# Gate matmuls of one image behind the last projection, and wide matmuls between merging groups

### What is the reference?

```python
# attention
h = h + attn(layernorm(h))         # 8 heads of 64, softmax(100 * score * scale), @ W_proj + b_proj
# feed-forward of x = layernorm(h), per image b
gh = relu(einsum('bsd,hd->bsh', x, gfc1_w) + gfc1_b)
g = (einsum('bsh,eh->bse', gh, gfc2_w) + gfc2_b).mean(axis=1)
W1m = W1 + einsum('be,efd->bfd', g, tv_W1)
W2m = W2 + einsum('be,edf->bdf', g, tv_W2)
hid = relu(einsum('bsd,bfd->bsf', x, W1m) + b1m[:, None, :])
out = einsum('bsf,bdf->bsd', hid, W2m) + b2m[:, None, :]
h = h + layernorm(x + out) * lng + lnb
```

### What does the change do?

Three things change in TensorE's order, with the matching order on ScalarE.

1. The four gate chunks of image 2 leave the end of image 2's unit, where they stood ahead of image 3's attention. Three of them now stand right behind image 3's projection, ahead of the turning of its rows, and the fourth behind that turning. The fourth uses PSUM bank 1 in place of 5. ScalarE sums two chunks ahead of the square root of image 3's second normalisation, the third behind that root, and the fourth behind the copies of the turned rows.
2. The matmuls on the identity at the end of the first phase are 8 in place of 6.
3. At the start of the second phase the eight matmuls on the identity go; the small matmul that spreads the gates moves behind the first merging group; one matmul on the identity of 512 columns stands behind each of the merging groups 1 to 6 of chunk 0 (groups are counted from 0; its bank is that of group 7, which comes last).

```diff
-        GATE_BANKS = [2, 3, 4, 5]
+
+        def gate_banks(i, p):
+            return [2, 3, 4, 1] if 2 * i + p + 2 == B else [2, 3, 4, 5]
...
-                    pe.wait_ge(gate_done[1 - p], DC * i + DC * (1 + p))
+                    if 2 * i + p + 1 < B:
+                        pe.wait_ge(gate_done[1 - p], DC * i + DC * (1 + p))
+                    else:
+                        pe.wait_ge(x2T_low[1 - p], NT * i + NT)
...
-                def gates(i, p, j=None):
+                def gates(i, p, j=None, chunks=range(DC)):
 
                     pe.wait_ge(x2T_low[p], NT * i + NT)
...
-                    for m in range(DC):
-                        columns_out(ps[:, GATE_BANKS[m], 0:SE], wg, p, m).then_inc(gate_mm[p], 1)
+                    if 2 * i + p + 1 == B:
+
+                        pe.wait_ge(gate_done[1 - p], DC * i + 2 * DC - 1)
+                    for m in chunks:
+                        columns_out(ps[:, gate_banks(i, p)[m], 0:SE], wg, p, m).then_inc(gate_mm[p], 1)
...
                     project(i, p)
                     if has_next:
                         values(j, o)
+                    else:
+                        gates(i, o, chunks=range(DC - 1))
                     turn_rows(i, p, x2_ready, x2T_mm, proj_banks(i, p))
                     if has_next:
                         squares(j, o)
+                    else:
+                        gates(i, o, chunks=(DC - 1,))
...
-                    gates(i, p, j if has_next else None)
+                    if has_second or not has_next:
+                        gates(i, p, j if has_next else None)
...
-                keep_warm(6)
+                keep_warm(8)
...
# ScalarE
                         turned_queries(j, o, range(HP2))
+                    if not has_next:
+                        gate_sums(i, o, range(DC - 2))
                     root_of_variance(i, p, var2, std2)
+                    if not has_next:
+                        gate_sums(i, o, (DC - 2,))
                     high_part(i, p, x2T_mm, x2T_high, proj_banks(i, p))
...
-                    gate_sums(i, p)
+                    if not has_next:
+                        gate_sums(i, o, (DC - 1,))
+                    if has_second or not has_next:
+                        gate_sums(i, p)
...
# second phase, TensorE
-                for _ in range(WARMING):
-                    pe.matmul(ps[:, 0, :], ident_r[:], tok_sample, start=True, stop=True)
-                spread_gates()
                 for k in range(units(0)):
                     merge(0, k)
+                    if k == 0:
+                        spread_gates()
+                    elif k < units(0) - 1:
+
+                        pe.matmul(ps[:, units(0) - 1, :], ident_r[:], tok_sample, start=True, stop=True)
                 hidden_units(0, 0)
```

More of the change, by code:

```diff
@@ L624, in attend, with gate_sums @@
                     high_of_pair(HP2 - 1)
-                def gate_sums(i, p):
-                    for m in range(DC):
+                def gate_sums(i, p, chunks=range(DC)):
+                    for m in chunks:
                         act.wait_ge(gate_mm[p], DC * i + m + 1)
-                        bank = ps[:, GATE_BANKS[m], 0:S]
+                        bank = ps[:, gate_banks(i, p)[m], 0:S]
                         nc.scalar.activation(bank, bank, ACT.Relu, bias=gate_bias[:, m:m + 1],
@@ L1097, in spread_gates @@
                               start=True, stop=True).then_inc(mix_mm, 1)
-                WARMING = 8
                 tok_sample = ident_r[:].unsqueeze(1).to_broadcast([P, 4, P])
```

### What did one profiled run look like?

How to read it: one execution, slowest core, us unless ns; L and a number is a source line. 1 busy time by engine, 2 the same in 40 slices (tenths; PEclk the granted TensorE clock), 3 DMA queues, 4 the chain that set the end, 5 groups by cost and what they waited for, 6 DMA issues and landing times.

```text
span 734.1 us, 13110 instructions; the slowest of 8 cores (726.6 to 734.1 us)
## 1 busy us (share of the span) xinstructions
PE 677.1 (92%) x4736; PEld 620.3 (84%) x4736; DVE 503.9 (69%) x929; ACT 451.9 (62%) x1071; POOL 335.7 (46%) x261
## 2 busy tenths in 40 slices
PE   3788999999999997899999999999999999999980
PEld 2466877887887885799999999999999999999970
DVE  2477475468347536234778998889988899888767
ACT  2362760664286263213777878878788787887561
POOL 0321402212020200202867778787787877878315
PEclk9797999999999899655999999999999999999995
DMA  8900003100200250171856655766556665575103
GB/s 212 272 7 1 0 1 90 46 1 1 100 1 1 87 203 0 33 270 52 296 170 237 218 174 164 243 236 217 178 166 238 235 215 175 168 256 166 52 12 122
DMA packets 25218, 97.54 MB, mean 133 GB/s; under 512 B 3250, under 2 KB 3378, under 8 KB 21826
## 3 DMA queue, kind: packets, MB, share of 16 engines
q1 hardware_dynamic: 25154, 96.71, 40.3%
HBM read 89.98 MB, written 6.72 MB: 132 GB/s over the span
## 4 chain that ended last, share of the span: by engine, by line
PE 54%; DVE 2%; ACT 1%; issue 0%; DVEq 0%
PE ps L1119 25%; PE ps L1132 14%; PE ps L1153 13%; PE ps L1151 1%; PE ps L1177 1%; DVE out_stats L1463 0%; DVE tv_pool L1473 0%; DVE tv L1480 0%; PE ps L1169 0%; ACT sums L1247 0%; DVE products L1487 0%; ACT tv_pool L1235 0%; PE ps L1088 0%; DVE tv L1487 0%; DVE shifts L1458 0%
## 5 line engine op out<-in xcount | busy, mean ns | idle before, releaser
L1332 POOL TENSOR_TENSOR sums<-sums,products 128x512 f32<-128x512 f32 x210 | 273.8, 1330 | 114.1 <-ACT products L1276 102.3
L1119 PE MATMUL ps<-gates,tv 128*128 128x64 f32 x1536 | 192.0, 282 | 0.0
L1119 PEld LDWEIGHTS ps<-gates,tv 128*128 128x128 f32 x1536 | 190.8, 201 | 0.1
L1276 ACT ACTIVATE products<-tv_pool,pool_gates 128x256 f32<-128x256 f32 x420 | 187.4, 505 | 0.3 <-POOL sums L1332 0.3
L1206 ACT CAST w<-ps 128x512 fp32r<-128x512 f32 x98 | 57.5, 587 | 101.5 <-DVE ps L1393 99.4
L1153 PE MATMUL ps<-hid,w 128*128 128x274 f32 x768 | 112.7, 293 | 0.0
L1153 PEld LDWEIGHTS ps<-hid,w 128*128 128x128 f32 x768 | 102.2, 189 | 0.0
L1398 DVE TENSOR_TENSOR w<-ps,w 128x512 fp32r<-128x512 f32 x98 | 67.2, 686 | 23.7 <-ACT w L1206 22.8
L1416 DVE TENSOR_TENSOR acc<-ps,acc 128x546 f32<-128x546 f32 x120 | 83.3, 714 | 0.1
L1393 DVE TENSOR_TENSOR ps<-ps,base 128x512 f32<-128x512 f32 x98 | 67.5, 688 | 19.7 <-PE ps L1119 19.2
L320 POOL TENSOR_TENSOR h<-h,norm_bias 98x512 f32<-98x512 f32 (+1 forms) x12 | 15.0, 1276 | 140.2 <-DVE rows L735 140.2
(11 more groups left out here) (165 smaller groups left out, 931.3 us busy)
## 6 DMA issues: line engine op xcount, KB each, us to landing
tv<-tv_W SPq DMA_DIRECT2D x90, 512.0 KB, 5.7
tv_pool<-tv_W_pool SPq DMA_DIRECT2D x16, 1024.0 KB, 5.5
base<-shared_W SPq DMA_DIRECT2D x16, 512.0 KB, 5.0
raw_patches<-x SPq DMA_DIRECT2D x4, 588.0 KB, 6.0
x_scratch<-xT SPq DMA_DIRECT2D x2, 1096.0 KB, 6.1
x<-x_scratch SPq DMA_DIRECT2D x2, 1096.0 KB, 11.2
v<-w_qkv SPq DMA_DIRECT2D x2, 1024.0 KB, 15.1
tv<-tv_W SPq DMA_DIRECT2D x1, 2048.0 KB, 11.1
```

The lines of the kernel that those rows point to most:

```text
L1119: m = pe.matmul(in_bank(c, k)[:, :, n * STRIPE:(n + 1) * STRIPE], lhs, gates[:], start=True, stop=True)
L1276: nc.scalar.activation(products[:, n // 2 % PRODUCTS, k], tv_pool[tc % 2][:, e], ACT.Copy, scale=pool_gates[:, 2 * pair + k, e:e + 1]).the ...
L1332: nc.gpsimd.tensor_tensor(total, total, products[:, m % PRODUCTS], ALU.add).then_inc(pooled, 1)
```

### What were the times without the change?

| what | value |
|---|---|
| median of 3 runs | 737.21 us (735.85 to 777.95) |
| the profiled execution | 735.88 us, span of its slowest core (core 5) 734.1 us |
| spans of the eight cores | 726.6 to 734.1 us |
| mean granted TensorE clock, core 5 | 0.937 |
| TensorE busy | 677.1 us (92%) |
| VectorE, ScalarE, GpSimd busy | 503.9, 451.9, 335.7 us |
| chain of work that ended last | TensorE 54%, VectorE 2%, ScalarE 1% |
| merging groups (L1119) | 192.0 us busy, 1536 matmuls |
| gates of image 3 (L357 from 297.85 us) | 8.79 us |
| granted clock, core 5, 302 to 303, 303 to 304, 304 to 305 us | 0.50, 0.87, 1.00 |

### What happened to the run time?

Faster: a run takes 0.88% less time than it did.

The changed kernel takes 730.39 us (median of 4 runs, 729.2 to 731.66), against 736.6 us for the kernel before in the same comparison (single executions far above the others are in the medians and ranges and not in the ratios: 777.95 us here, and below, with a lower clock on one die, 793.08 and 813.14 us with the second phase's edit alone and 758.17 us without the identity matmuls). The ratio is 0.9912, 95% interval 0.9896 to 0.9927: 0.9% faster, within 2%. The profiled execution took 729.2 us; its slowest core was core 4 with a span of 727.4 us, and the eight spans were 721.8 to 727.4 us at mean granted clocks of 0.943 to 0.947 (before 726.6 to 734.1 us at 0.937 to 0.946). The total busy time of TensorE went from 677.1 to 672.9 us, although it is 4736 matmuls in both kernels: more of the work ran at the higher clock.

A forecast was written before the change was run, and what follows sets the result against it. The prediction took TensorE's order to set the time where the change acts. Its terms, -4.4 - 0.2 + 0.4 - 1.2 = -5.4 us, took 737.2 to 731.8 us; it predicted 731.5 us, 80% range 720 to 736.5 us.

The forecast's parts named there:

- The earlier attention: Start of image 3's attention: it can start 6.1 us earlier, the lower clock takes back 1.7 us, -4.4 us.
- The gap behind the projection: Behind image 3's projection: three chunks fill TensorE's 4.27 us wait, a new wait of about 1.7 us comes, -0.2 us.
- The second phase: Eight identity matmuls (3.78 us) go, six return (+2.6 us): -1.2 us; two more ahead of the barrier add 0.4 us.
- The clock of the merging: Merging of chunk 0: identity matmuls fill a ninth of its time, so no earlier rise of the clock from 1.2 GHz.
- The forecast's rival: Merging: wide matmuls raise the clock after two or three groups, another -10 us, 721 us; chance one in four.

### Why was the prediction right?

The main cause of the gain is that image 3's attention no longer stands behind image 2's gate matmuls. With the gates alone moved the kernel was 0.85% faster (ratio 0.9915, interval 0.9891 to 0.9939), as much as with the whole change (0.9912); with only the rest of the change it was 0.39% faster. The forecast was 731.5 us, measured were 730.4 us. Its terms gave -5.4 us, the stages measured -6.35 us. Its parts were not all as good as its sum.

- The earlier attention. The prediction said that attention waits only for an exponential that is done 6.1 us earlier, and that the lower clock, which falls on attention in place of the gates, takes back 1.7 us: -4.4 us. Measured were 6.10 us less ahead of attention and 1.91 us more in it: -4.2 us. The clock was 0.50 in attention's first five microseconds and 0.99 behind them.
- The gap behind the projection. It said that three chunks fill it, that ScalarE's table load comes behind two sums and leaves a wait of about 1.7 us, and that this part is worth -0.2 us. The wait was there (1.44 us ahead of the turning, 1.79 us more from the projection's end to the turning), and with the square root put ahead of the sums it was gone and 1.60 us came back. But the term was too small, and this is the step that missed its size: it measured -1.05 us (+1.79 - 2.84). Before, the clock fell during the 4.27 us in which TensorE was idle (0.76 from 292 to 294 us, 0.50 from 294 us on), and image 3's gates took 8.79 us for 48 matmuls; over the smaller gap of 1.44 us it stayed at 1.00, and 60 took 7.88 us. The Trainium skill says in "TensorE: Matmul & The Clock Gate", Part 1, that "the default state is throttled, and activity releases the throttle". The rows of this gap agree: 0.65 granted from 290 to 302 us on core 4 before, 1.00 from 292 to 302 us after. Those of the merging do not: TensorE was busy for all of 309 to 338 us and the granted clock stayed at 0.50, and there the measurement decides.
- The second phase. It said that eight identity matmuls go (-3.8 us) and six come (+2.6), together with the moved small matmul -1.2 us, and two more ahead of the barrier +0.4 us. Measured were -4.29 + 3.27 = -1.02 us and +0.45 us. With the six left out the merging took 28.04 us in place of 30.60, shorter by their own length, so they bought nothing.
- The clock of the merging. It said that it would not rise earlier, since the six fill a ninth of the time and the merging of before stayed at 1.2 GHz even with eight wide matmuls straight ahead. The outcome was so: 0.50 from 309 to 338 us. The reason given was weak. Eight ahead can be enough: with the gates alone moved, the clock rose on two cores of eight in the profiled execution and their merging took 14.5 in place of 27.3 us, and in three of 20 executions of the kernel before one core was quicker by some 20 us at a mean clock of 0.976 (in which stage is not known). With sixteen ahead it rose on all eight. Four matmuls in each place in place of one were enough as well: the clock rose behind the first row of four and the kernel took 722.9 us. Whether the length of a row or the share of wide matmuls decides was not separated. The forecast's rival, 721 us if the clock rose after the first groups, thus came near for a denser form of the same idea; as it had a chance of one in four, the 0.18 for a gain of over 2% did not go with it.
- What it left out: the end behind the first hidden matmul was 0.54 us shorter. Of this, 0.50 us lie in the first seven microseconds, where the clock came back sooner. Worked out from its share of the microsecond in which it rose (0.93 from 341 to 342 us on core 4; before, 0.68 from 347 to 348 us on core 5), it rose an estimated 3.5 us behind the first hidden matmul, where before it took 4.5 us. Why it came back sooner was not tested.

The parts do not add: the second phase's edit alone gave 0.39%, and nothing on top of the moved gates. With the gates moved, the clock falls right at the first merging group, which then takes 3.64 us in place of 2.16, and the eight old identity matmuls had become cheaper (3.10 in place of 3.78 us on the cores read). From the second phase's first matmul to its first hidden one it is 32.7 us with the edit and 32.6 us without.

### What carries over to other kernels?

Work that only fills time belongs where the engine waits, not ahead of work that is ready; but put it on the other engine's queue with care, since a sum ahead of a root brought a table load of 1.28 us onto the path. Wide matmuls that only serve the clock have to be tried for their number and place: six single ones between the groups cost 2.6 us and gave nothing, while sixteen in a row ahead of them cost some 5.4 us and brought the merging from 28.0 us (none between the groups) to 14.3 us, so that the kernel took 718.3 us in place of 730.4. And when cores differ by more than 10 us with the same work, compare their clocks: the quick ones show what all could do.

### What was not expected of the hardware?

- The fp32 merging groups of 64 columns did not raise the granted clock in 27 us of unbroken work, yet they ran at 1.00 to their end, 14.3 to 14.5 us for eight groups in place of 27.3, where the clock had fallen after the barrier and wide matmuls had raised it again just ahead of them. Where it was still up from the first phase, it fell at the start of the first group (the changed kernel, 3.64 us) or during it (2.16 to 2.33 us), and the later groups took 3.5 us and more each.
- Where the clock falls again after the barrier hangs on small shifts of the work before. The first merging group took 3.64 us in the changed kernel and 2.31 us (core 1; 2.1 to 2.3 us on all eight) with the square root put ahead of the sums, which had only removed a wait some 14 us earlier.
- In all three timelines of ScalarE that were read, the table load stands straight ahead of the square root in the engine's order. Where the root came first it ran while the engine would wait anyway (285.87 us before, followed by 6.52 us of waiting, hidden); with two sums ahead of the root it ran behind them (290.26 us after, on the path). The Trainium skill gives 1283 ns for it in "ScalarE activation tables: per-element evaluation and per-set limits", What a function is on this engine; the rows show 1.28 us.
